# Row numbers of the attention stage's gathers: from a staged copy in a loop to the index tile in written-out code

**Profiler page.** One profiled execution on the slowest core, in us unless ns is written; L12 is line 12 of the kernel. 1 busy time (PEld: TensorE's weight loads), 2 busy tenths in 40 slices (PEclk: granted clock), 3 DMA queues, 4 the chain that ended last, 5 costly groups with the idle time before them and its releaser, 6 DMA issues. The chain is left out here.

```text
span 2606.5 us, 36548 instructions
## 1 busy us (share of the span) xinstructions
PE 2207.7 (85%) x7534; PEld 1259.5 (48%) x7534; DVE 1799.5 (69%) x3162; ACT 1379.3 (53%) x2429; POOL 1666.1 (64%) x1678
## 2 busy tenths in 40 slices
PE   6998999999999999999555556569987996888876
PEld 3554455555555555555233333346654664455544
DVE  5665666667667667666377777769986996666664
ACT  5776777877877877877232222235442443222222
POOL 3345666766766766764477777467747774677765
PEclk9999999999999999999766666589998998988888
DMA  3446554454454454453234444312211222111121
GB/s 118 133 134 113 118 142 130 122 143 130 120 145 130 118 146 130 118 146 115 80 109 112 111 115 113 89 40 59 56 47 42 61 57 53 32 47 48 47 53 39
DMA packets 263787, 251.74 MB, mean 97 GB/s; under 512 B 67112, under 2 KB 203329, under 8 KB 263738
## 3 DMA queue, kind: packets, MB, share of 16 engines
q1 hardware_dynamic: 203490, 206.22, 28.1%
q0 software_dynamic: 59200, 44.60, 8.0%
q10 hardware_dynamic: 1048, 0.40, 0.1%
HBM read 84.79 MB, written 166.80 MB: 97 GB/s over the span
## 5 line engine op out<-in xcount | busy, mean ns | idle before, releaser
L733 POOL TENSOR_TENSOR arena<-arena 128x500 f32<-128x500 f32 x300 | 373.8, 1248 | 378.4 <-ACT arena L1242 351.8
L827 POOL DMA_INDIRECT work<-h_rows,row_stage x300 | 400.5, 1335 | 139.8 <-POOL row_stage L824 69.9
L969 DVE SCALAR_TENSOR_TENSOR bank<-bank,bias_h,arena 128x500 f32<-128x500 f32 x300 | 223.3, 744 | 204.7 <-PE bank L1449 199.1
L780 POOL DMA_INDIRECT arena<-h_rows,row_stage x200 | 255.2, 1276 | 94.8 <-issue 48.8
L1449 PE MATMUL bank<-arena,Whh 128*128 128x500 f32 x600 | 301.9, 585 | 6.1 <-DVE arena L984 6.1
L1442 PE MATMUL bank<-arena,Whh 128*128 128x500 f32 x600 | 304.0, 588 | 1.4 <-DVE edge_cols L920 0.9
L1447 PE MATMUL bank<-arena,Whh 128*128 128x500 f32 x600 | 301.3, 584 | 0.0
L1553 PE MATMUL bank<-work,Wet 128*128 128x500 f32 x600 | 273.5, 600 | 24.4 <-DVE work L1115 24.4
L1237 ACT ACTIVATE arena<-bank,bias_g 128x500 f32<-128x500 f32 x300 | 203.3, 678 | 113.1 <-PE bank L1442 112.9
L1418 PEld LDWEIGHTS bank<-ident,arena 128*125 128x125 f32 x1200 | 177.8, 188 | 144.2 <-issue 134.1
L1242 ACT ACTIVATE arena<-bank,bias_g 128x500 f32<-128x500 f32 x300 | 203.1, 677 | 65.1 <-PE bank L1447 39.9
(11 more groups left out here) (187 smaller groups left out, 4512.6 us busy)
## 6 DMA issues: line engine op xcount, KB each, us to landing
h_rows<-arena SPq DMA_DIRECT2D x100, 448.0 KB
h_rows<-arena SPq DMA_DIRECT2D x200, 224.0 KB
arena<-in_x SPq DMA_DIRECT2D x100, 224.0 KB
out<-arena SPq DMA_DIRECT2D x100, 224.0 KB
h_rows<-work SPq DMA_DIRECT2D x75, 224.0 KB
work<-slot_type SPq DMA_DIRECT2D x25, 250.0 KB, 4.2
work<-slot_dst SPq DMA_DIRECT2D x24, 250.5 KB, 3.5
h_rows<-zero_rows SPq DMA_DIRECT2D x25, 224.0 KB
```

What stands on the lines that cost most here:

```text
L733: p.tensor_tensor(Keep[:, l % 2, :], Zg[:, l % 2, :], Fd[:, par * LANES + l, :] if s == 0 else Hd[:, l, :], ALU.mult).then_inc(d_keep, 1)
L780: p.indirect_dma_start(rows[:, b, j * wide:(j + 1) * wide], None, table, bass.IndirectOffsetOnAxis(ap=row_stage[:, b, w, j:j + 1], axis=0) ...
L827: p.indirect_dma_start(HG[:, b, j * D:(j + 1) * D], None, h_rows[t], bass.IndirectOffsetOnAxis(ap=row_stage[:, b, 0, j:j + 1], axis=0),).t ...
L969: v.scalar_tensor_tensor(out=n_banks[q % 3], in0=n_banks[q % 3], scalar=bias_h[:, 2:3], in1=Rg[:, b, :], op0=ALU.add, op1=ALU.mult).then_i ...
```

**Starting point.**

- median of 3 runs: 2609.35 us (2608.68 to 2612.54)
- profiled execution: 2608.27 us, span 2606.5 us
- attention stage's indirect transfers: 1272.3 to 1661.3 us of the span
- busy in all: PE 2207.7, DVE 1799.5, POOL 1666.1, ACT 1379.3 us
- share of 1400 to 1500 us: PE 60%, DVE 74%, POOL 76%, ACT 28%

**Task.**

```python
h = jnp.maximum(_layernorm(x, axis=-1), 0.0)
x = x + _L0_gnn_ref(h, edge_index, W, a)     # attention
...
def _L0_gnn_ref(h, edge_index, W, a):
    wh = (h @ W).reshape(n, N_HEADS, HEAD_DIM)
    e = leaky_relu(s_src[src] + s_dst[dst], 0.2)       # s_*: einsum of wh with a
    ex = jnp.exp(e - segment_max(e, dst)[dst])
    w = ex / segment_sum(ex, dst)[dst]
    return segment_sum(w[:, :, None] * wh[src], dst).reshape(n, OUT_DIM)
h = jnp.maximum(_layernorm(x, axis=-1), 0.0)
x = x + _L1_gnn_ref(h, src, dst, edge_type_4, ...)     # 3 steps of messages and a GRU, then a readout
return x
```

**Change tried.** GpSimd's loop over the attention tiles is written out in the program, all 25 tiles, so that each tile's number is a constant. The copy of row numbers to the small tile, its semaphore and the wait are gone; each transfer takes its column of 125 row numbers from the 100-column index tile. The transfers, their order and their waits for buffers stay as they are. Other engines' programs are not touched.

```diff
--- before.py
+++ after.py
@@ -327,7 +327,6 @@
         wse_mm = sem("wse_mm")
 
         a_open = sem("a_open")
-        a_staged = [sem(f"a_staged{w}") for w in range(2)]
         a_rows_in = [sem(f"a_rows_in{b}") for b in range(2)]
         a_edges_in = [sem(f"a_edges_in{b}") for b in range(2)]
         a_src_turned = sem("a_src_turned")
@@ -765,20 +764,15 @@
 
             def fetch(i, b, w):
 
-                if not (isinstance(i, int) and i < 2):
-                    if w == 0:
-                        pool.wait_ge(a_src_turned, i - 1)
-                    else:
-                        pool.wait_ge(a_dst_turned, i - 1)
-                        pool.wait_ge(a_kept, i - 1)
-                ks = slice(i * J, (i + 1) * J) if isinstance(i, int) else bass.ds(i * J, J)
-                p.tensor_copy(row_stage[:, b, w, :],
-                              (dst_pair_idx if w else src_row_idx)[:, ks]).then_inc(a_staged[w], 1)
-                alone(pool, a_staged[w], i + 1, pool_passed)
-                rows, wide, table = ((XS, D, h0_rows), (XD, 2 * D, node_pairs))[w]
+                if i >= 2 and w == 0:
+                    pool.wait_ge(a_src_turned, i - 1)
+                elif i >= 2:
+                    pool.wait_ge(a_dst_turned, i - 1)
+                    pool.wait_ge(a_kept, i - 1)
+                rows, wide, table, idx = ((XS, D, h0_rows, src_row_idx), (XD, 2 * D, node_pairs, dst_pair_idx))[w]
                 for j in range(J):
                     p.indirect_dma_start(rows[:, b, j * wide:(j + 1) * wide], None, table,
-                                         bass.IndirectOffsetOnAxis(ap=row_stage[:, b, w, j:j + 1], axis=0),
+                                         bass.IndirectOffsetOnAxis(ap=idx[:, i * J + j:i * J + j + 1], axis=0),
                                          ).then_inc(a_rows_in[b], 16)
 
             dense_moments = 5 * NG
@@ -791,17 +785,18 @@
                 p.tensor_tensor(a_rstd[:], a_ve[:], minus_half[:, 0:J], ALU.pow).then_inc(a_x1_rstd, 1)
 
             def attend(i, b, last):
-                if not (isinstance(i, int) and i < 2):
+                if i >= 2:
                     x1_rstd(i - 2)
                 if not last:
                     fetch(i + 1, 1 - b, 1)
-                if not (isinstance(i, int) and i + 2 >= ET):
+                if i + 2 < ET:
                     fetch(i + 2, b, 0)
 
             fetch(0, 0, 0)
             fetch(0, 0, 1)
             fetch(1, 1, 0)
-            run(pool, attend, ET, 3)
+            for i in range(ET):
+                attend(i, i % 2, i == ET - 1)
             x1_rstd(ET - 2)
             x1_rstd(ET - 1)
 
```

**Forecast.** GpSimd was taken to bound the attention stage; 13.8 us of copies plus 45.9 us of waits less 15.0 us of gaps gave 44.7 us, less 2 us: 2609.35 - 42.7, about 2567 us, range 2557 to 2586.

**Effect.** Faster: a run takes 1.1% less time than it did.

| | before | after |
|---|---|---|
| median | 2610.94 us (2608.68 to 2613.10, 4 runs) | 2582.57 us (2581.85 to 2585.00, 4 runs) |
| ratio | | 0.9893, 95% interval 0.9876 to 0.9910 |
| span of the profiled execution | 2606.5 us | 2581.0 us |
| POOL instructions, busy | 1678, 1666.1 us | 1628, 1676.1 us |
| attention stage, from GpSimd's first memset (1268.76; 1270.17) to its first copy for the message stage (1696.85; 1671.41) | 428.1 us | 401.2 us |

What follows compares the result with a forecast made beforehand.

Steps and rivals of the forecast that it cites:

- GpSimd bounds the stage and goes from tile to tile without rest: Attention stage: GpSimd bounds the core without resting on another engine, 15.86 us per tile over 21 tiles, 14.1 after the change.
- The copies, 13.8 us, and the waits behind them less ordinary gaps, 30.9 us, go away: 44.7 us in all: GpSimd, attention stage: 50 copies (13.8 us) and their waits (45.9 us) go, 15.0 us of ordinary gaps come: 44.7 us saved.
- Straight-line code or a column of a wide index tile might cost more: GpSimd's 200 attention transfers: 0.25 us more on each is 50 us, giving about 2615 us; chance of slower 0.03.
- VectorE, at 13.2 us per tile, would not take over, so nearly all is kept: Attention stage: tiles after the last transfer, where GpSimd only waits for VectorE, end 13.2 us apart, below the forecast 14.1.
- 2 us are taken off because transfers may inherit slowness beside VectorE: GpSimd, attention stage: some copies were slow beside VectorE's work; transfers moving there may inherit that, so 2 us are taken off.

**Why the prediction was right, and why a third of its gain did not come.**

**Main cause.** The change took 13.8 us of copies and 35.2 us of idle time from GpSimd, which paces the attention stage, and the stage became 26.9 us shorter (428.1 to 401.2 us), the kernel 28.4 us faster where 42.7 us were forecast. Of these 49.0 us, 22.2 us came back as longer transfers: 200 of them took 255.2 us before and 277.4 us after. They are longer because more of their starts now fall into VectorE instructions that read two operands from SBUF (66 instead of 41), and such a transfer is held almost to the end of that instruction: 31.7 us in all instead of 10.0. With one of those operands taken from PSUM the transfers of the changed kernel fell from 277.4 to 245.7 us, and its time from 0.9893 to 0.9775 of the kernel before.

The measured 2582.57 us lie in the forecast range, 2557 to 2586 us, 3.4 us from its upper end. The direction came from a right account of what GpSimd loses. That the range held is in part luck, because nothing in its sum put the longer transfers at more than 2 us.

- *GpSimd bounds the stage and goes from tile to tile without rest.* Right: in the steady part it waited for no other engine before or after, and the time per tile followed its program, with the held transfers in it, 15.86 us before and 15.00 after. Forecast was 14.1.
- *The copies, 13.8 us, and the waits behind them less ordinary gaps, 30.9 us, go away: 44.7 us in all.* Right, and a little small: GpSimd lost 49.0 us, as the first gap of the stage fell from 3.12 to 0.76 us as well, and the gap ahead of a tile's destinations to 0.23 us where 0.30 was put. Between two kernels whose VectorE instructions took one operand from PSUM, so that most holds were gone, the change was worth 46.4 us.
- *Straight-line code or a column of a wide index tile might cost more.* Neither did. With the loop written out and the copies kept the kernel took 0.9998 of the time before (0.9988 to 1.0007); transfers from the index tile took 1.21 us wherever VectorE did not hold them.
- *VectorE, at 13.2 us per tile, would not take over, so nearly all is kept.* This step failed. It compared two engines as if each ran alone. VectorE's own work did not fill the tile, as it still waited for GpSimd once in each, yet it gates GpSimd within the tile. GpSimd's deviation step releases VectorE's normalisation (2.70 us of waiting ahead of it in the tile shown); VectorE then runs through its scans and differences in a fixed order; and a transfer late in the tile starts within one of the differences and is held almost to its end. After it come the deviation step and the next release. A pause removed ahead of that point is waited out there.
- *2 us are taken off because transfers may inherit slowness beside VectorE.* This is the term that was mis-sized: that VectorE makes GpSimd's work slower was named, and it cost 22.2 us. The prediction took the transfers of before, 255.2 us, as a constant, though the trace of the kernel before held transfers of 1.21 us beside some of up to 1.85 us, and did not ask what ran on VectorE at those moments.

That a removed pause is waited out was tested: with the copy and its wait put back ahead of the destination transfers alone, GpSimd again had that work, and a tile still took 15.00 us; the transfers were 19.0 us shorter in return, and the kernel took 0.9904 of the time before. With the copy put back ahead of the sources alone, later in the tile, a tile took 15.81 us, nearly all of the old 15.86, and the kernel 0.9974 of the time before. So almost the whole gain per tile belongs to the copy ahead of the sources. Removing the one ahead of the destinations as well is worth about 3 us by the trace, mostly in the filling of the stage; that is less than two time ratios can tell apart here.

Open: the rule of the hold, laid over VectorE's rows of the changed kernel, gave 16.4 us per tile for the second of these runs and was 0.6 us too long; VectorE's rows move with GpSimd's, but no run shows that this is all of it. And the first destination transfer of a tile still took 1.29 to 1.31 us, beside VectorE's normalisation with one tensor operand, when the two-operand reads were gone; and ten transfers of the changed kernel were held by 0.16 us each in VectorE's conversion of bytes, which reads one tensor from SBUF. Two SBUF operands are therefore not the only thing that holds a transfer, and this share, 2.0 and 1.6 of the 35.4 us by which the transfers exceeded 1.21 us each, was not taken apart.

**What to carry to other kernels.**

The length of an indirect transfer or a copy on GpSimd was not a constant here: take the shortest length as its own cost (1.21 us for the transfer), and look up what VectorE was doing wherever it is longer. When an engine releases another once a tile and is held by it later in the tile, a removed pause is worth only what no later hold takes back; find that last hold in the two timelines before adding up the savings. An index that needs a copy only because of a loop register cost more here by the wait behind the copy (0.95 us) than by the copy (0.18 us).

**What the runs showed of the hardware.**

An indirect transfer on GpSimd took 1.21 us by itself and up to 2.08 us when it started in a VectorE scan with two SBUF operands; in a scan of the same length with one operand in PSUM it took 1.21 us. Over all transfers of the stage, before and after, the hold ended 0.18 to 0.20 us before the recorded end of a scan and 0.11 to 0.14 us before that of a two-operand `TENSOR_TENSOR`. A small SBUF copy on GpSimd was held in the same way (0.57 us in the kernel before, when it started in such a VectorE instruction, against 0.18 to 0.20). The reverse exists as well: VectorE's normalisation, four instructions with SBUF input and output, took 412 ns each after the change, where a tile's first transfer starts beside it, and 342 ns in the kernel before, where the copy and its wait lay there; with the copy put back ahead of the destinations alone it took 342 ns again.
